# Unsplit float32 operands for the first feed's projection, one load ahead of two sends, and new instruction orders in a vision-tower kernel on eight cores

**Profile.** The page is one execution under the profiler, slowest core; times in us unless marked ns, Lnnn a source line. Parts: engine busy times, 40 slices in busy tenths (PEclk is TensorE's granted clock), DMA queues, the critical chain, the costliest instruction groups (busy, mean ns, idle before and its releaser), DMA issues.

```text
span 105.5 us, 2123 instructions; the slowest of 8 cores (104.1 to 105.5 us)
## 1 busy us (share of the span) xinstructions
PE 97.4 (92%) x758; PEld 86.9 (82%) x758; DVE 78.3 (74%) x175; ACT 50.5 (48%) x129; POOL 54.3 (51%) x127
## 2 busy tenths in 40 slices
PE   5999999699999999999999996999999999999940
PEld 3369999688998969989988895878899799999930
DVE  1130675686697899879999999979889469889850
ACT  4010020001145513275795627999965893475720
POOL 7940000000895606999999999998099730300000
PEclk9999999999999999999999999999999999999996
DMA  0989999999999999999999998760000030003102
GB/s 16 223 162 316 314 285 330 340 328 335 258 273 408 373 314 329 344 324 340 347 333 331 333 336 348 230 259 12 0 0 6 20 94 0 0 0 116 43 22 61
DMA packets 5129, 22.42 MB, mean 213 GB/s; under 512 B 623, under 2 KB 1711, under 8 KB 5118
## 3 DMA queue, kind: packets, MB, share of 16 engines
q1 hardware_dynamic: 5092, 22.19, 65.2%
q10 hardware_dynamic: 26, 0.09, 0.5%
HBM read 21.08 MB, written 1.20 MB: 211 GB/s over the span
## 4 chain that ended last, share of the span: by engine, by line
PE 38%; POOL 29%; DMA 14%; issue 6%; ACT 4%; SPq 3%; DVE 2%; ACTq 0%; POOLq 0%
PE ps L618 34%; DMA xs<-x 14%; POOL h_lo L1142 9%; POOL inv_std L1108 4%; POOL inv_std L1132 3%; POOL w_f L1096 2%; SPq L452 2%; DVE pooled L532 2%; PE ps L783 1%; POOL phat_split L426 1%; POOL phat_split L429 1%; PE ps L766 1%; POOL phat_tok L418 1%; POOL uhat_split L440 1%; ACT L1021 1%
## 5 line engine op out<-in xcount | busy, mean ns | idle before, releaser
L532 DVE TENSOR_REDUCE pooled<-xs 128x98 f32<-128x1568 f32 (+1 forms) x30 | 42.8, 1452 | 9.2 <-DMA xs<-x 8.9
L618 PE MATMUL ps<-nothing 128*128 128x120 f32 (+1 forms) x226 | 36.6, 300 | 1.3 <-POOL nothing L1055 1.3
L618 PEld LDWEIGHTS ps<-nothing 128*128 128x128 f32 x226 | 29.8, 194 | 4.2 <-issue 2.5
L618 PE MATMUL ps<-h_hi,w_parts 128*128 128x392 f32 (+1 forms) x90 | 23.1, 325 | 0.0
L618 PE MATMUL ps<-h_lo,w_parts 128*64 128x392 f32 (+3 forms) x60 | 17.6, 316 | 0.0
L1021 ACT ACTIVATE h_f<-ps 128x392 f32<-128x392 f32 (+1 forms) x30 | 12.8, 437 | 7.1 <-PE ps L618 5.3
L618 PEld LDWEIGHTS ps<-h_hi,w_parts 128*128 128x128 f32 x90 | 15.0, 190 | 0.8 <-ACT h_hi L1023 0.2
L1123 POOL TENSOR_TENSOR u_split<-p_tok,zero 98x48 fp32r<-98x48 f32 x8 | 2.2, 274 | 24.2 <-ACT p_tok L962 24.2
L1142 POOL TENSOR_TENSOR h_lo<-h_f,h_hi 128x392 fp32r<-128x392 f32 x10 | 10.1, 1036 | 0.2 <-ACT h_hi L1023 0.2
L618 PEld LDWEIGHTS ps<-h_lo,w_parts 128*64 128x64 f32 (+1 forms) x60 | 9.6, 162 | 0.5 <-POOL h_lo L1142 0.2
L1132 POOL TENSOR_TENSOR inv_std<-var,minus_half 98x2 f32<-98x2 f32 x8 | 6.2, 781 | 5.6 <-DVE var L581 5.1
(11 more groups left out here) (127 smaller groups left out, 151.2 us busy)
## 6 DMA issues: line engine op xcount, KB each, us to landing
xs<-x SPq DMA_DIRECT2D x24, 784.0 KB, 26.0
out<-out_a SPq DMA_DIRECT2D x3, 196.0 KB, 1.9
w0t<-wfc SPq DMA_DIRECT2D x1, 576.0 KB, 23.8
w_f<-wproj SPq DMA_DIRECT2D x1, 576.0 KB, 26.7
wqkv_sb<-wqkv SPq DMA_DIRECT2D x1, 432.0 KB, 5.1
out<-out_b SPq DMA_DIRECT2D x3, 98.0 KB, 3.6
out<-out_a SPq DMA_DIRECT2D x2, 98.0 KB, 1.7
out<-out_b SPq DMA_DIRECT2D x2, 49.0 KB, 2.3
```

The source lines that it names most:

```text
L532: dve.tensor_reduce(pooled[:, g, at], xs[:, g % XBUFS, at], AX.X, ALU.add).then_inc(reduced, 1)
L618: return pe.matmul(o, a, b, start=start, stop=stop)
```

**Old kernel.**

| what | value |
|---|---|
| median of 2 runs | 107.69 us (107.45 to 107.93) |
| profiled execution: its own time; span of its slowest core | 107.31 us; 105.5 us |
| spans of the 8 cores | 104.1 to 105.5 us |
| TensorE busy | 97.4 us (92%), 758 matmuls, of them 226 on zeros |
| VectorE busy | 78.3 us (74%) |
| ScalarE busy | 50.5 us (48%) |
| GpSimd busy | 54.3 us (51%) |
| chain of waits, by engine | PE 38%, POOL 29%, DMA 14% |
| `gelu` writing the high part (L1023) | 10 activations of 128x392, 511 ns mean |
| `low_part` on GpSimd (L1142) | 10 of 128x392, 1036 ns mean |
| `join_out` of a 392-column feed on VectorE | 0.62 us |
| last x tile issued; x tiles from issue to landing | at 65.9 us; 6.5 us at the least |

**Reference program.**

```python
# x: 64 images, 12 channels, 224 x 224, float32; 14 x 14 patches = 196 tokens of 192
pooled = x.reshape(B, C, 14, 16, 14, 16).sum(axis=(3, 5))
h = einsum('bcij,ce->bije', pooled, channel_weights).reshape(B, 196, 192)
# attention with one head
q, k, v = split(layernorm(h) @ W_qkv + b_qkv, 3)
h = h + softmax(q @ k.T / sqrt(192)) @ v
# feed-forward, 768 hidden; C0, C1, c0b, c1b are masks weighted by alpha_e, alpha_r
g = gelu_tanh(layernorm(h) @ (w_fc * C0).T + b_fc * c0b)
h = h + g @ (w_proj * C1).T + b_proj * c1b
```

**Change tried.**

`PLAIN` now holds feed 0. Its six units are not split: ScalarE writes only the float32 result of the gelu, and `project_plain` takes it with the float32 weights in two matmuls instead of five. No high part, no low part and no `join_out` are made for this feed; `take_b` on ScalarE writes the last 64 output rows in place of `take_low`. `load 23` is issued ahead of the two sends of feed 0, the load of W_qkv behind those of the biases and of `full`. All five orders are replaced. Feeds 1 to 4 are computed as before.

```diff
-PLAIN = frozenset()
+PLAIN = frozenset({0})
 SP_ORDER
-    ("load_wqkv",), ("load_biases",), ("load_full",), ("load", 0), ...
+    ("load_biases",), ("load_full",), ("load_wqkv",), ("load", 0), ...
-    ("load", 22), ("send", 0, 0), ("send", 0, 1), ("load", 23),
+    ("load", 22), ("load", 23), ("send", 0, 0), ("send", 0, 1),
 DVE_ORDER
-    ("reduce", 19, 1), ("join_out", 0), ("reduce", 20, 0), ("reduce", 20, 1), ("reduce", 21, 0), ("reduce", 21, 1),
-    ("maxima", 4), ("maxima", 5), ("norm1", 6), ("reduce", 22, 0), ("reduce", 22, 1), ("reduce", 23, 0),
-    ("reduce", 23, 1), ("high_part", 1, 4), ...
+    ("reduce", 20, 0), ("reduce", 20, 1), ("reduce", 21, 0), ("maxima", 4), ("reduce", 21, 1), ("reduce", 22, 0),
+    ("reduce", 22, 1), ("reduce", 23, 0), ("reduce", 23, 1), ("norm1", 6), ("maxima", 5), ("context", 4), ...
 PE_ORDER
-    ("project_hi", 0, 0), ("project_lo", 0, 0), ("apply_g2", 2), ("apply_g2", 3), ("project_hi", 0, 2), ...
+    ("project_plain", 0, 0), ("turn_u", 2), ("turn_u", 3), ("project_plain", 0, 1), ("apply_g2", 2), ...
 ACT_ORDER
-    ("copy_p", 5), ("take_low", 0), ("take_out", 0), ("gelu", 1, 0), ("gelu", 1, 1), ("gelu", 1, 2), ...
+    ("copy_p", 5), ("gelu", 0, 5), ("gelu", 1, 0), ("gelu", 1, 1), ("take_b", 0), ("take_out", 0), ...
 POOL_ORDER
-    ("low_part", 0, 0), ("low_part", 0, 1), ("low_part", 0, 2), ("root2", 2), ("root2", 3), ("scale_u", 2),
-    ("scale_u", 3), ("low_part", 0, 3), ("low_part", 0, 4), ("low_part", 0, 5), ("root1", 4), ("root1", 5),
+    ("root2", 2), ("root2", 3), ("scale_u", 2), ("scale_u", 3), ("root1", 4), ("root1", 5),
```

More of the change, by code:

```diff
@@ L127 @@
 SP_ORDER = (
-    ("load_wqkv",), ("load_biases",), ("load_full",), ("load", 0), ("load", 1), ("load", 2), ("load", 3), ("load", 4),
+    ("load_biases",), ("load_full",), ("load_wqkv",), ("load", 0), ("load", 1), ("load", 2), ("load", 3), ("load", 4),
     ("load", 5), ("load", 6), ("load", 7), ("load_wfc",), ("load", 8), ("load", 9), ("load", 10), ("load", 11),
     ("load_wproj",), ("load", 12), ("load", 13), ("load", 14), ("load", 15), ("load", 16), ("load", 17), ("load", 18),
-    ("load", 19), ("load", 20), ("load", 21), ("load", 22), ("send", 0, 0), ("send", 0, 1), ("load", 23),
+    ("load", 19), ("load", 20), ("load", 21), ("load", 22), ("load", 23), ("send", 0, 0), ("send", 0, 1),
     ("send", 1, 0), ("send", 1, 1), ("send", 2, 0), ("send", 2, 1), ("send", 3, 0), ("send", 3, 1), ("send", 4, 0),
@@ L136 @@
     ("centre",), ("reduce", 0, 0), ("reduce", 1, 0), ("reduce", 2, 0), ("reduce", 3, 0), ("reduce", 4, 0),
[L137 to L140, removed]
@@ L141 @@
-    ("context", 2), ("context", 3), ("reduce", 15, 0), ("norm2", 2), ("norm2", 3), ("reduce", 16, 0),
-    ("reduce", 17, 0), ("reduce", 18, 0), ("reduce", 18, 1), ("norm1", 4), ("norm1", 5), ("reduce", 19, 0),
-    ("reduce", 19, 1), ("join_out", 0), ("reduce", 20, 0), ("reduce", 20, 1), ("reduce", 21, 0), ("reduce", 21, 1),
-    ("maxima", 4), ("maxima", 5), ("norm1", 6), ("reduce", 22, 0), ("reduce", 22, 1), ("reduce", 23, 0),
-    ("reduce", 23, 1), ("high_part", 1, 4), ("context", 4), ("low_part", 1, 4), ("norm1", 7), ("maxima", 6),
@@ L146 @@
[L146 to L155, removed]
+    ("norm1", 0), ("reduce", 5, 0), ("reduce", 6, 0), ("centre_basis",), ("norm1", 1), ("reduce", 7, 0),
@@ new lines @@
+    ("maxima", 0), ("stack_g2",), ("reduce", 8, 0), ("reduce", 9, 0), ("maxima", 1), ("reduce", 10, 0), ("norm1", 2),
+    ("reduce", 11, 0), ("context", 0), ("context", 1), ("norm1", 3), ("stack_f",), ("norm2", 0), ("maxima", 2),
+    ("norm2", 1), ("reduce", 12, 0), ("maxima", 3), ("reduce", 13, 0), ("reduce", 14, 0), ("context", 2),
+    ("context", 3), ("reduce", 15, 0), ("norm2", 2), ("norm2", 3), ("reduce", 16, 0), ("reduce", 17, 0),
+    ("reduce", 18, 0), ("norm1", 4), ("norm1", 5), ("reduce", 18, 1), ("reduce", 19, 0), ("reduce", 19, 1),
@@ new lines @@
+    ("reduce", 20, 0), ("reduce", 20, 1), ("reduce", 21, 0), ("maxima", 4), ("reduce", 21, 1), ("reduce", 22, 0),
+    ("reduce", 22, 1), ("reduce", 23, 0), ("reduce", 23, 1), ("norm1", 6), ("maxima", 5), ("context", 4),
+    ("high_part", 1, 4), ("norm1", 7), ("high_part", 1, 5), ("low_part", 1, 4), ("norm2", 4), ("scale_p", 7),
+    ("context", 5), ("maxima", 6), ("low_part", 1, 5), ("maxima", 7), ("norm2", 5), ("join_out", 1), ("context", 6),
+    ("context", 7), ("high_part", 2, 0), ("low_part", 2, 0), ("high_part", 2, 1), ("high_part", 2, 2), ("norm2", 6),
@@ new lines @@
+    ("low_part", 2, 1), ("low_part", 2, 2), ("norm2", 7), ("high_part", 2, 3), ("low_part", 2, 3),
+    ("high_part", 2, 4), ("low_part", 2, 4), ("high_part", 2, 5), ("low_part", 2, 5), ("high_part", 3, 0),
+    ("scale_u", 7), ("high_part", 3, 1), ("low_part", 3, 0), ("low_part", 3, 1), ("join_out", 2), ("high_part", 3, 2),
+    ("low_part", 3, 2), ("high_part", 3, 3), ("high_part", 3, 4), ("low_part", 3, 3), ("low_part", 3, 4),
+    ("high_part", 3, 5), ("low_part", 3, 5), ("high_part", 4, 0), ("low_part", 4, 0), ("high_part", 4, 1),
@@ L156 @@
+    ("low_part", 4, 1), ("high_part", 4, 2), ("low_part", 4, 2), ("high_part", 4, 3), ("low_part", 4, 3),
+    ("high_part", 4, 4), ("low_part", 4, 4), ("high_part", 4, 5), ("low_part", 4, 5), ("join_out", 3),
+    ("join_out", 4),
 )
 PE_ORDER = (
-    ("warm", 4), ("turn_cw",), ("coefficients0",), ("idle", 3, 8), ("queries_keys",), ("idle", 3, 8),
-    ("token_matrix",), ("idle", 3, 3), ("lane_matrix",), ("idle", 3, 9), ("sum_rows", 0, 0), ("coefficients1", 0),
-    ("idle", 3, 6), ("sum_rows", 0, 1), ("idle", 3, 3), ("coefficients1", 1), ("idle", 3, 8), ("coefficients1", 2),
@@ L161 @@
[L161 to L195, removed]
@@ L196 @@
-    ("project_hi", 4, 3), ("project_lo", 4, 3), ("project_hi", 4, 4), ("project_lo", 4, 4), ("project_hi", 4, 5),
-    ("project_lo", 4, 5),
+    ("warm", 4), ("turn_cw",), ("idle", 3, 1), ("coefficients0",), ("idle", 3, 8), ("queries_keys",), ("idle", 3, 9),
+    ("token_matrix",), ("idle", 3, 10), ("lane_matrix",), ("idle", 3, 10), ("coefficients1", 0), ("idle", 3, 2),
+    ("sum_rows", 0, 0), ("idle", 3, 8), ("coefficients1", 1), ("idle", 3, 2), ("sum_rows", 0, 1), ("idle", 3, 7),
+    ("sum_rows", 1, 0), ("coefficients1", 2), ("idle", 3, 1), ("bases",), ("idle", 3, 3), ("sum_rows", 1, 1),
@@ new lines @@
+    ("idle", 3, 1), ("turn_phat", 0), ("turn_basis",), ("idle", 3, 1), ("idle", 7, 2), ("idle", 3, 1), ("idle", 7, 1),
+    ("idle", 3, 1), ("scores", 0), ("gram_basis",), ("idle", 7, 1), ("idle", 3, 1), ("turn_phat", 1), ("idle", 7, 3),
+    ("idle", 3, 1), ("scores", 1), ("turn_probs", 0), ("idle", 7, 1), ("fold_f",), ("weigh", 0), ("sum_rows", 2, 0),
+    ("sum_rows", 2, 1), ("idle", 3, 1), ("idle", 7, 1), ("idle", 3, 1), ("turn_probs", 1), ("idle", 7, 1),
+    ("idle", 3, 1), ("idle", 7, 1), ("idle", 3, 1), ("weigh", 1), ("idle", 3, 1), ("sum_rows", 3, 0),
@@ new lines @@
+    ("sum_rows", 3, 1), ("idle", 7, 2), ("turn_u", 0), ("turn_phat", 2), ("idle", 7, 2), ("apply_g2", 0),
+    ("turn_u", 1), ("scores", 2), ("idle", 7, 1), ("apply_g2", 1), ("idle", 7, 2), ("turn_phat", 3), ("idle", 7, 1),
+    ("turn_probs", 2), ("idle", 7, 1), ("scores", 3), ("idle", 7, 3), ("add_resid", 0), ("idle_into", 0, 2),
+    ("turn_uhat", 0), ("turn_uhat", 1), ("turn_probs", 3), ("weigh", 2), ("idle_into", 0, 2), ("hidden", 0, 0),
+    ("hidden", 0, 1), ("idle_into", 0, 1), ("weigh", 3), ("hidden", 0, 2), ("project_plain", 0, 0), ("turn_u", 2),
@@ new lines @@
+    ("turn_u", 3), ("project_plain", 0, 1), ("apply_g2", 2), ("apply_g2", 3), ("hidden", 0, 3), ("hidden", 0, 4),
+    ("sum_rows", 4, 0), ("sum_rows", 4, 1), ("project_plain", 0, 3), ("project_plain", 0, 2), ("turn_uhat", 2),
+    ("turn_uhat", 3), ("sum_rows", 5, 0), ("sum_rows", 5, 1), ("hidden", 0, 5), ("hidden", 1, 0),
+    ("project_plain", 0, 4), ("hidden", 1, 1), ("project_plain", 0, 5), ("hidden", 1, 2), ("turn_phat", 4),
+    ("turn_phat", 5), ("add_resid", 1), ("scores", 4), ("project_hi", 1, 0), ("project_lo", 1, 0),
@@ new lines @@
+    ("idle_into", 1, 1), ("hidden", 1, 3), ("project_hi", 1, 2), ("sum_rows", 6, 0), ("hidden", 1, 4),
+    ("sum_rows", 6, 1), ("turn_probs", 4), ("project_hi", 1, 1), ("project_lo", 1, 1), ("project_lo", 1, 2),
+    ("hidden", 1, 5), ("sum_rows", 7, 0), ("idle_into", 1, 2), ("scores", 5), ("weigh", 4), ("sum_rows", 7, 1),
+    ("project_hi", 1, 3), ("project_lo", 1, 3), ("turn_u", 4), ("turn_probs", 5), ("idle_into", 1, 1),
+    ("apply_g2", 4), ("turn_phat", 6), ("weigh", 5), ("project_hi", 1, 4), ("scores", 6), ("turn_phat", 7),
@@ new lines @@
+    ("project_lo", 1, 4), ("turn_u", 5), ("scores", 7), ("idle_into", 1, 1), ("apply_g2", 5), ("project_hi", 1, 5),
+    ("turn_probs", 6), ("project_lo", 1, 5), ("turn_probs", 7), ("weigh", 6), ("turn_uhat", 4), ("turn_uhat", 5),
+    ("idle_free", 1, 2), ("weigh", 7), ("turn_u", 6), ("hidden", 2, 0), ("hidden", 2, 1), ("idle_free", 1, 1),
```

(59 more changed lines are left out.)

**After the run.** New time over old: 1.042, so slower.

The changed kernel takes 112.16 us (median of 11 runs, 111.27 to 112.75) against 107.47 us for the kernel before in the same comparison: a ratio of 1.042, 95% interval 1.038 to 1.046. It is slower, by 4.7 us. The profiled execution has spans of 108.5 to 109.9 us over its cores, where the kernel before had 104.1 to 105.5 us. It isn't one core, and it isn't the clock of TensorE, which was granted at 0.993 to 0.999 of full on every core (0.991 to 1.000 before). In some executions of any of these kernels some cores run longer at a lower clock; the ratios in this document leave those executions out, the medians and ranges don't.

What follows compares the result with a forecast made beforehand. Three engines close to full from 54 to 74 us, the chain running through GpSimd; 1.2 us saved on TensorE plus about 1.2 us of idle filled, 2.4 us, gives 105.3 us, likeliest 105.4 us, range 103.6 to 107.4 us.

Steps and rivals of the forecast that it cites:

- relief of GpSimd: Feed 0's six low parts dropped from GpSimd, 6 x 1.04 = 6.2 us, not all of it reaching the end.
- 1.2 us saved on TensorE: Feed 0's units on TensorE: plain 0.68 us each where split cost 0.89 us, 1.2 us less over the feed.
- the sum: Whole kernel: 1.2 us saved on TensorE plus about 1.2 us of idle filled, 2.4 us, giving 105.3 us.
- a plain unit: One unsplit unit of feed 0 on TensorE, put at 0.68 us against 0.89 us for a split one.
- a row "x8": TensorE profile row read as eight float32 matmuls of 384 columns in 2.67 us, 0.33 us each.
- the low parts on the chain of waits: Feed 0's six low parts on GpSimd, on the chain for 3.03 + 2.59 = 5.6 us.
- the idle time of TensorE that the forecast filled with 1.2 us of work: TensorE's 1.2 us idle from 54 to 74 us, expected to take earlier work as GpSimd's relief ends feed 1 earlier.
- the prediction's strongest rival: New orders make an engine wait for VectorE; images 6 and 7 start 2 to 3 us late, 108 us; over 2% slower 0.06.
- The last tile ahead of the sends, and the reductions moved ahead: Last tile issued earlier, reductions ahead of the maxima and a norm: perhaps another 0.5 to 1 us for image 7.

**Why the prediction was wrong.**

The forecast was 105.4 us, 2% faster, from relief of GpSimd (6 us of low parts) and 1.2 us saved on TensorE. Measured: 112.16 us, slower by 4.2% (3.8 to 4.6%). The range missed, and so did the direction.

**The main cause is the float32 projection's price on TensorE.** With feed 0 unsplit and every order as before, the kernel took 111.39 us, slower by 3.4% (2.7 to 4.1%). The same kernel with fp32r tiles of the same shapes in those twelve matmuls (so that the first feed's output is not the reference's) took 107.32 us, level with the kernel before (ratio 0.993 to 1.002). The 4.1 us between the two are the extra passes, shown by that one exchange.

**Where the sum failed: a plain unit was priced at 0.68 us instead of 1.43 us.** The prediction read a row "x8" of 384-column float32 matmuls, 2.67 us long, as eight matmuls of 0.33 us. The code behind that row issues four (two halves, two accumulation steps): each float32 matmul is recorded twice, and costs 0.67 us. With feed 0 unsplit in the old orders four float32 matmuls of 392 columns took 2.87 us, 0.72 us each; an fp32r one takes 0.18 to 0.19 us. So a unit of two float32 matmuls costs 1.43 us and one of five fp32r matmuls 0.89 us: over six units +3.2 us on TensorE, not -1.2 us. The trace of before could have told it twice over, as its start-up loop (`warm`) of four float32 matmuls stands there as "x8" as well:

```profile
1.32 5.36 PE L618 MATMUL ps<-nothing 128*128 128x512 f32 x8 [1.32 <-POOL nothing L1055]
```

By the Trainium skill, page "FP8 and Floating Point Precision", section "TensorE Precision Notes", true FP32 takes four passes; 0.72 against 0.18 to 0.19 us agrees.

**What reached the end is more than the 3.2 us, because every engine keeps its order.** With feed 0 unsplit in the old orders VectorE idled 3.25 us for the scores of image 4, with the reductions of the last two tiles queued behind that wait; image 7 began its first norm at 79.80 us, with fp32r operands at 75.64 us and in the kernel before, on the same core number, at 74.66 us. At the end 4.2 us of the delay are left (median span of the eight cores 108.75 against 104.55 us).

**The relief of GpSimd was worth nothing at the end.** The prediction took the low parts on the chain of waits as time to be had, if only in part. They were taken away with TensorE made cheaper as well, in the kernel of 107.32 us, and nothing came back, neither the low parts nor the idle time of TensorE that the forecast filled with 1.2 us of work. So in the old orders the forecast would have missed even with cheap matmuls. When GpSimd gave up its 6 us, it waited instead: in that run it idled 2.65 us for VectorE's variance (core 0), and image 7 still began its first norm at 75.64 us. The likely reason is that image 7's tiles are reduced by VectorE, which was busy 18.6 us of the 20 from 54 to 74 us; no run with a lighter VectorE tests it. The chain had named one of three engines that were all nearly full (18.8 to 19.0 us of 20).

**The new orders: a second loss, which overlaps the first.** That these orders would make engines wait and start the tail of images 6 and 7 late, with 108 us, was the prediction's strongest rival. Four kernels, median span of the cores in us:

| | two fp32r matmuls a unit | two float32 matmuls a unit |
|---|---|---|
| old orders | 104.1 | 108.75 |
| new orders | 107.25 | 109.45 |

The lower left is the kernel with the new orders, ten matmuls on zeros fitted into TensorE's waits, and the second weights made earlier, which by itself changes nothing (112.14 us with float32). The passes cost 4.65 us in the old orders and 2.2 us in the new ones; the new orders cost 3.15 us without the passes and 0.7 us with them. The 3.15 and 2.2 us rest on one profiled execution of each kernel, on different chips, and the timed comparison of the lower left kernel was inconclusive; on its own chip its cores at a clock of 0.998 or more had a median span of 106.85 us, only 1.0 us over the kernel before there (105.85 us). How large the orders' loss is without the passes is therefore known only as about 1 to 3 us. With the passes, the 0.7 us lie within what the timings leave open (ratio 1.034, 1.027 to 1.041, in the old orders, and 1.042, 1.038 to 1.046, in the new ones).

The starts of images 6 and 7 show where the two meet (medians of the eight cores). With float32 the new orders begin image 6's first norm at 76.56 us, 2.3 us later than the old ones (74.25 us), since it stands behind the reductions of the last tiles. Image 7's begins at 78.70 us, about 1 us sooner than in the old ones (79.75 us), which the moved reductions were meant to give. With fp32r operands it is 76.28 us against 75.14 us, about 1 us later. What comes behind is longer in both: from image 7's first norm to the end, the old orders take 29.0 us with either kind of operand (the kernel before 29.6 us), and the new ones 30.5 us with either. That holds on every core of these four kernels (28.9 to 29.3 us against 30.3 to 31.4 us); no run shows which step of the new lists it is.

Changing only one of the two back would not have saved the change. That is shown for the orders (111.39 us with the old ones). For the passes it is less firm: with fp32r operands under the new orders three kernels took 111.5 to 112.1 us, but two of them ran at a low clock and the third had too much filler; the fitted one took 111.93 us where the kernel before took 110.49 us.

**The last tile ahead of the sends, and the reductions moved ahead.** The prediction gave them 0.5 to 1 us together, for image 7. The last tile's load moved alone gave a ratio of 1.001 (0.997 to 1.005), that is nothing. With all new orders and float32 matmuls image 7 did begin about 1 us sooner than with the old ones, but the end came no earlier. No run moves the reductions alone.

Open: how the new orders would do with the split operands and lists mended for them. The one try took 115.80 us, at a clock of 0.955 to 0.970, and says little. The later load of W_qkv was not tried alone either.

**What to carry to other kernels.**

Before a matmul is priced from a row, hold the count in the row against the number that the code issues: here each float32 matmul stood as two records, and at 392 columns one of them costs TensorE as much as about four fp32r ones (0.72 against 0.18 us), where here it replaced two and a half. An engine that is on the chain of waits while two others are nearly full may yield nothing when it is relieved, as here; ask which engine is next, and price the change on that one first. With fixed orders on every engine, look for what stands behind each wait: a delay of 3 us on TensorE held up reductions that had nothing to do with it. And follow a gain to the end: with float32 matmuls the new orders began image 7 about 1 us sooner and took 1.5 us longer behind it.

**What the runs showed of the hardware.**

Taking work off TensorE can lower its clock. In the new orders with fp32r operands TensorE idled 2.48 us from 59 us on (4.86 us busy of the 8 from 54 to 62 us), and the granted clock was 0.53 from 62 to 70 us and 0.66 from 70 to 74 us, so near the 1.2 GHz level for most of it; in the same stretch of the old orders, with matmuls on zeros between the steps, it stayed at 1.00 though TensorE was idle 2.35 us of the 16 from 58 to 74 us. With the float32 passes in its place TensorE was busy without a gap there, and the clock stayed at 1.00 in the changed kernel. The Trainium skill, page "TensorE: Matmul & The Clock Gate", Part 1, "The HAM clock gate", says that the array is throttled by default and activity releases it; the fall behind the idle time, and the return to 1.00 from 74 us on (TensorE was busy 4.00 us of 4 from 70 to 74 us), agree with that. Filler has to be fitted, though: 23 matmuls kept the clock at 0.994 to 1.000 and overran the waits that they filled, while 10 fitted ones held it at 1.000 on five of eight cores (0.984 at the least), with a median span 1.75 us shorter on another chip (109.0 against 107.25 us).
